# Third attention layer: the maxima of two heads taken in the two row halves of TensorE, with 4 + 2 banks instead of 3 + 3, all of the denominators added on GpSimd, masks built in the setup phase and first loads ordered by head

## The chip, the cores and the metric

One core of one Trainium2 chip runs the whole program. The metric is the device time of one launch in microseconds (us), the median of three runs. TensorE's clock has two levels, 1.2 and 2.4 GHz; the profile gives the share of the higher one that was granted.

## The reference

Four layers, each a cross attention and a feed-forward part, on 2048 tokens of 256 features against 1601 context tokens. The change lies in the first three attentions, mostly in the third (16 heads of 64):

```python
Q = split_heads(queries @ Wq.T + bq)      # [16 heads, 2048, 64]
K = split_heads(keys @ Wk.T + bk)         # [16 heads, 1601, 64]
V = split_heads(values @ Wv.T + bv)
e = jnp.einsum('bhmd,bhnd->bhmn', Q, K)
a = jax.nn.softmax(e, axis=-1)
O = jnp.einsum('bhmn,bhnd->bhmd', a, V)
```

The first layer (16 heads of 16) adds a padding mask and a causal mask to its scores; the second has 8 heads of 32. The number subtracted inside a softmax cancels, so it need not be the exact maximum.

## The kernel before

`attention` (L864) serves the first three layers under the names a0, a1 and a2. It runs a prologue phase (L1050) and then a loop (L1106) over pairs of groups of 4 heads. In the loop one **step** is one block of 512 queries of one group, 8 steps to an iteration, and one **turn** of a step is one block of 128 keys (13 turns; the last has 65 keys). a2 has four groups, so 16 steps.

Queries and keys are cut into 16-bit parts. In a2 (two fp16 parts, three products) the products are packed into two chunks along the 128 rows of the array: chunk 0 holds q0·k0 in rows 0 to 63 and q0·k1 in rows 64 to 127, chunk 1 holds q1·k0 in rows 0 to 63 and, in rows 64 to 66, minus the maximum in three parts against a constant.

The work of a step, by engine:

- **Scores** (TensorE, L1207): for each turn and head two products of 512 columns into one bank of a ring of `ST_N` = 3 banks. The wait at L1202 holds a score until the exponential that used its bank is done. ScalarE takes each bank with one `Exp` (L1340) into `e_st`, three turns deep.
- **Values** (TensorE, L1232): two calls a turn, one after score 2 and one after score 3, each with the two heads of a result bank side by side in the column halves of the array (fp32, so two passes). They belong to the turn before.
- **Maxima for the next step** (TensorE L1001, VectorE L1019): for each of 4 heads, 4 blocks of 128 queries and 4 chunks of keys (512, 512, 512 and 65 columns) one product over chunk 0, 64 tiles a step, in a ring of `SMAX_N` = 3 banks; VectorE reduces each tile to one column. The hand-written order puts one tile after each score and one more after values (L1287, L1295), six a turn, so the tiles are done in turn 10. In turn 11 the 64 columns are reduced, turned over by TensorE (L1009) and sent through DRAM into the query tile of the next step.
- **Denominators** (L1136): GpSimd adds three heads of each turn's exponentials into `acc` and VectorE adds the fourth. In turn 1 of the next step TensorE sums over the partitions (`sum_up`, L1246), into a bank of the score ring; ScalarE takes that out (L1321) and, in the turn before, the results (L1317).

Each engine's order is written out by hand, and a wait stands in front of the instruction that it holds. The prologue of each attention loads all keys and the first queries of a group (`load_k`, `load_q`), in the first layer also the padding rows, and computes the maxima of step 0; its TensorE waits for all of these loads (L1089, L1090). VectorE first fills the constant rows (L1098) and, in a0, six rows of the query tile (L1100), on which the query loads wait.

`setup` (L103) loads the inputs; `mask_tables` (L795) is a phase of its own between the projection and the attention of the first layer: it loads the mask words, cuts the padding row into three parts on VectorE and builds two triangles on GpSimd.

Of the kernel before, what the change touches and what calls it, by code (L numbers as in the profile page):

```python
# [21 lines left out]
P = 128  # L22
T = 2048
# [79 lines left out]
def setup(nc, C, A):  # L103

    with phase(nc, "loaded", "built", "cleared") as (block, loaded, built, cleared):
        @block.sync
        def _(sp):
            sp.dma_start(C.xT[:, :, :], A["xT"].rearrange("(c p) t -> p c t", p=P)).then_inc(loaded, 16)
            sp.dma_start(C.ctxT[:, :, 0:S], A["ctxT"].rearrange("(c p) t -> p c t", p=P)).then_inc(loaded, 16)
            sp.dma_start(C.gates[:, 0:4], A["g_xattn"].partition_broadcast(P)).then_inc(loaded, 16)  # L110
            sp.dma_start(C.gates[:, 4:8], A["g_ffn"].partition_broadcast(P)).then_inc(loaded, 16)
            sp.wait_ge(loaded, 64)

        @block.scalar
        def _(act):
            act.wait_ge(loaded, 64)
            act.activation(C.gates[:, :], C.gates[:, :], ACT.Tanh)

        @block.vector
        def _(dve):  # L120
            dve.memset(C.ctxT[:, :, S:T], 0.0)
            dve.memset(C.mean_w[:, :], 1.0 / D)
            dve.memset(C.ones32[:, :], 1.0)
            dve.memset(C.eps[:, :], LN_EPS)

        @block.gpsimd
        def _(pool):
            pool.memset(C.ident[:, :], 1.0).then_inc(cleared, 1)
            pool.memset(C.identb[:, :], 1.0).then_inc(cleared, 1)
            pool.memset(C.identh[:, :], 1.0).then_inc(cleared, 1)  # L130
            pool.memset(C.pick_block[:, :, :], 0.0).then_inc(cleared, 1)
            pool.wait_ge(cleared, 4)
            for m in (C.ident, C.identb, C.identh):
                pool.affine_select(out=m[:, :], in_=m[:, :], compare_op=ALU.is_equal, fill=0.0, base=0,
                                   pattern=[[-1, P]], channel_multiplier=1).then_inc(built, 1)

            pool.affine_select(out=C.pick_block[:, :, :], in_=C.pick_block[:, :, :], compare_op=ALU.not_equal,
                               fill=1.0, base=0, pattern=[[-32, TB], [0, P]], channel_multiplier=1).then_inc(built, 1)
# [652 lines left out]
class Masks:  # L791
    pass


def mask_tables(nc, C, A, held):  # L795


    M = Masks()

    def sb(name, shape, dt=F32):  # L800
        return tile(nc, held, name, shape, dt)

    M.pad_parts = sb("pad_parts", [P, 3, S], BF16)
    M.no_maxima = sb("no_maxima", [P, HG, TW], BF16)
    M.pad_col, M.pad_col2 = sb("pad_col", [P, KT]), sb("pad_col2", [P, KT])
    M.above = sb("above", [P, 3 * P + TW])
    M.below = sb("below", [P, P], BF16)
    M.neg_ident = sb("neg_ident", [P, 3, P], BF16)
    with ExitStack() as inner:
        row_i = tile(nc, inner, "row_i", [1, S], I32)  # L810
        pad_row, pad_left = tile(nc, inner, "pad_row", [1, S]), tile(nc, inner, "pad_left", [1, S])
        col_i = tile(nc, inner, "col_i", [P, KT], I32)
        with phase(nc, "ints_in", "step", "built") as (block, ints_in, step, built):
            mask = A["mask"]

            @block.sync
            def _(sp):
                sp.dma_start(row_i[:, :], mask.rearrange("(a s) -> a s", a=1)).then_inc(ints_in, 16)
                sp.wait_ge(step, 1)
                with nc.allow_non_contiguous_dma("1601 mask words, once"):  # L820
                    sp.dma_start(col_i[:, 0:KT - 1], mask[0:(KT - 1) * P].rearrange("(k p) -> p k", p=P)).then_inc(ints_in, 16)
                    sp.dma_start(col_i[0:KLAST, KT - 1:KT], mask[(KT - 1) * P:S].rearrange("(p k) -> p k", k=1)).then_inc(ints_in, 16)

            @block.vector
            def _(dve):
                dve.memset(col_i[:, :], 0).then_inc(step, 1)
                dve.wait_ge(ints_in, 48)
                dve.tensor_copy(pad_row[:, :], row_i[:, :]).then_inc(step, 1)
                dve.tensor_copy(M.pad_col[:, :], col_i[:, :]).then_inc(step, 1)
                dve.wait_ge(step, 3)  # L830

                dve.tensor_scalar(pad_row[:, :], pad_row[:, :], 1.0, NEG, ALU.subtract, ALU.mult).then_inc(step, 1)
                dve.tensor_scalar(M.pad_col[:, :], M.pad_col[:, :], 1.0, NEG, ALU.subtract, ALU.mult).then_inc(step, 1)
                dve.wait_ge(step, 5)
                dve.memset(M.no_maxima[:, :, :], 0.0)
                dve.tensor_copy(M.pad_parts[0:1, 0, :], pad_row[:, :]).then_inc(step, 1)
                dve.wait_ge(step, 6)
                dve.tensor_tensor(pad_left[:, :], pad_row[:, :], M.pad_parts[0:1, 0, :], ALU.subtract).then_inc(step, 1)
                dve.wait_ge(step, 7)
                dve.tensor_copy(M.pad_parts[0:1, 1, :], pad_left[:, :]).then_inc(step, 1)  # L840
                dve.wait_ge(step, 8)
                dve.tensor_tensor(M.pad_parts[0:1, 2, :], pad_left[:, :], M.pad_parts[0:1, 1, :], ALU.subtract)
                dve.tensor_scalar(M.pad_col2[:, :], M.pad_col[:, :], NEG, None, ALU.subtract)
                for n in range(3):
                    dve.tensor_scalar(M.neg_ident[:, n, :], C.identb[:, :], -NEG_PARTS[n], None, ALU.mult)

            @block.gpsimd
            def _(pool):
                pool.memset(M.above[:, :], 1.0).then_inc(built, 1)
                pool.memset(M.below[:, :], 1.0).then_inc(built, 1)  # L850
                pool.wait_ge(built, 2)

                pool.affine_select(out=M.above[:, :], in_=M.above[:, :], compare_op=ALU.is_gt, fill=0.0,
                                   base=-3 * P, pattern=[[1, 3 * P + TW]], channel_multiplier=-1).then_inc(built, 1)

                pool.wait_ge(built, 3)
                pool.tensor_scalar(M.above[:, :], M.above[:, :], -NEG, 0.0, ALU.mult, ALU.add)

                pool.affine_select(out=M.below[:, :], in_=M.below[:, :], compare_op=ALU.is_gt, fill=0.0,
                                   base=0, pattern=[[-1, P]], channel_multiplier=1).then_inc(built, 1)  # L860
    return M


def attention(nc, C, name, heads, dh, split, q_scr, k_scr, v_scr, m_scr, out, columns, masks=None,  # L864
# [17 lines left out]
    m_row, m_chunk = rows[-1], len(chunks) - 1  # L882
    pad_at = m_row + 3
    max_rows = rows[0] if masks is None else pad_at + 3
    assert m_row + 3 <= P and max_rows <= P
    wide = dh == 64
    pv_banks = 2 if wide else 1
    own_sum = columns == dh
    beside = wide
    taken = pv_banks + (1 if own_sum and not beside else 0)  # L890
    results = pv_banks + (1 if own_sum else 0)
    POOL_HEADS = 3
# [52 lines left out]
    with ExitStack() as held:  # L945
# [5 lines left out]
        v_st = sb("v_st", [P, 2, KT, HG, columns])  # L951
        e_st = sb("e_st", [P, E_SLOTS, HG, TW])
# [14 lines left out]
        def load_parts(sp, dst, src, side, g, cols, sem):  # L967

            for ch, pairs in enumerate(chunks):
                for n, pair in enumerate(pairs):  # L970
                    from_ = src[pair[side], bass.ds(g * (HG * dh), HG * dh), cols]
                    sp.dma_start(dst[n * dh:(n + 1) * dh, ch], from_.rearrange("(h d) t -> d h t", d=dh)).then_inc(sem, 16)

        def load_k(sp, slot, g, sem):
            load_parts(sp, k_st[:, slot], k_scr, 1, g, slice(0, S), sem)

# [17 lines left out]
        def scores_for_max(pe, s, at, u, c, smax_done, smax_ready):  # L994


            j, d = divmod(u, TB)
            count = ring_of_tile(at, u * KC + c)
            if count >= SMAX_N:
                pe.wait_ge(smax_done, count - SMAX_N + 1)  # L1000
            pe.matmul(C.ps[:, SMAX + count % SMAX_N, 0:chunk_cols(c)],  # L1001
                      q_st[0:max_rows, s % Q_SLOTS, 0, j, d * P:(d + 1) * P],
                      k_st[0:max_rows, s // TB % 2, 0, j, c * TW:c * TW + chunk_cols(c)],
                      start=True, stop=True).then_inc(smax_ready, 1)
# [45 lines left out]
        with phase(nc, "k_in", "q_in", "later_in", "m_out", "m_in", "smax_ready", "smax_done", "m_step", "mT_ready", "mrow_ready",  # L1050
# [37 lines left out]
            def _(pe):  # L1088
                pe.wait_ge(k_in, 16 * (n_prod + (0 if masks is None else 2 * 3)))  # L1089
                pe.wait_ge(q_in, 16 * q_loads)  # L1090
                for u in range(UNITS):
                    for c in range(KC):
                        scores_for_max(pe, 0, 0, u, c, smax_done, smax_ready)
# [1513 lines left out]
```

## Time and profile before

| what | value |
|---|---|
| median of three runs | 5430.07 us (5429.27 to 5433.93) |
| the profiled execution's own time | 5429.43 us |
| its span in the profile | 5427.7 us |
| granted clock over the span | 0.886 |
| TensorE / VectorE / ScalarE / GpSimd busy | 81% / 67% / 41% / 32% |

The profile shows one execution. A row of `lines` gives busy time, mean duration and the idle time before it; the timeline gives start, duration, engine, line and tiles, with the idle time and what ended it in brackets, and merges neighbours of one kind (x4). Matmuls are pipelined: a product's duration is longer than the distance to the next one's start, and it is these distances that count for TensorE.

### The profile page before, as it was taken

What the parts mean: (1) busy time and instruction counts of PE and PEld (TensorE: products, weight loads), DVE (VectorE), ACT (ScalarE), POOL (GpSimd) and SP (SyncE); (2) the same over time, 40 slices, a digit from 0 to 9 for tenths busy, and PEclk for the clock granted to TensorE, in tenths of its full rate; (3) what the DMA queues carried; (4) which work ended last, traced back from release to release, by engine and by line L of the source; (5) the groups of instructions that cost most, each with busy time, mean ns of one, the idle gap of its engine ahead of it and who ended that gap; (6) DMA issues with size and microseconds to landing.
All of it is one profiled execution on the core that took longest, in us unless ns stands there. A gap on an engine that the chain in (4) does not pass through costs nothing. (4 is left out here: it accounts for less than half of the span.)

```text
span 5427.7 us, 70923 instructions
## 1 busy us (share of the span) xinstructions
PE 4416.8 (81%) x26366; PEld 1862.8 (34%) x26378; DVE 3640.4 (67%) x5205; ACT 2201.7 (41%) x3349; POOL 1735.9 (32%) x1087
## 2 busy tenths in 40 slices
PE   5897997627899887797999899977996777677775
PEld 2232332313222235442222222234443444344443
DVE  6787787574777221246777677742227999799995
ACT  1676775202466422343555455521113333233331
POOL 0000000020000000003666566620005888688882
PEclk7899998869799898898999999988997877687777
DMA  4111010001200002233020202035001000000000
GB/s 127 27 29 20 19 31 26 0 0 57 43 16 8 22 4 93 92 142 83 20 51 20 51 21 51 20 130 78 23 2 33 9 6 9 9 8 6 9 6 21
DMA packets 198910, 193.57 MB, mean 36 GB/s; under 512 B 66603, under 2 KB 170475, under 8 KB 197944
## 3 DMA queue, kind: packets, MB, share of 16 engines
q1 hardware_dynamic: 194424, 180.86, 13.0%
q10 hardware_dynamic: 4160, 8.39, 0.4%
q8 instruction: 201, 3.29, 0.3%
q14 instruction: 125, 1.02, 0.1%
HBM read 122.71 MB, written 59.89 MB: 34 GB/s over the span
## 5 line engine op out<-in xcount | busy, mean ns | idle before, releaser
L1340 ACT ACTIVATE a2e_st<-ps,fp_cols 128x512 f32<-128x512 f32 (+1 forms) x832 | 534.0, 685 | 466.8 <-PE ps L1207 466.4
L2418 ACT ACTIVATE e_heads<-ps 128x1024 f32<-128x1024 f32 (+1 forms) x416 | 403.0, 1020 | 778.7 <-PE ps L2374 778.7
L1019 DVE TENSOR_REDUCE a2mx_part<-ps 128x1 f32<-128x512 f32 x1088 | 586.5, 569 | 186.6 <-PE ps L1001 185.7
L1136 POOL TENSOR_TENSOR a2acc<-a2acc,a2e_st 128x1536 f32<-128x1536 f32 (+1 forms) x176 | 619.8, 3521 | 263.0 <-ACT a2e_st L1340 260.7
L2471 POOL TENSOR_TENSOR sum_a<-e_heads 128x1024 f32<-128x1024 f32 (+1 forms) x208 | 489.1, 2351 | 545.4 <-ACT e_heads L2418 544.7
L2475 POOL TENSOR_TENSOR sum_a<-sum_a 128x512 f32<-128x512 f32 (+5 forms) x624 | 509.8, 817 | 48.9
L1207 PE MATMUL ps<-a2q_st,a2k_st 128*128 128x512 f16 (+3 forms) x1664 | 484.0, 383 | 14.3 <-issue 9.4
L1019 DVE TENSOR_REDUCE a0mx_part<-ps 128x1 f32<-128x512 f32 (+1 forms) x816 | 424.4, 565 | 102.3 <-PE ps L1001 98.6
L2454 DVE TENSOR_TENSOR e_heads<-e_heads,ps 128x2048 f32<-128x2048 f32 (+1 forms) x208 | 475.6, 2286 | 7.2
L2363 PE MATMUL ps<-q_heads,k_heads 96*128 96x128 bf16 (+1 forms) x3328 | 313.6, 254 | 195.9 <-ACT e_heads L2418 164.5
L1232 PE MATMUL ps<-a2e_st,a2v_st 128*64 128x512 f32 (+1 forms) x1664 | 448.8, 618 | 0.0
L1001 PE MATMUL ps<-a0k_st,a0q_st 102*128 102x512 bf16 x1088 | 355.7, 353 | 76.4 <-DMA a0q_st<-no_maxima 43.0
L2374 PE MATMUL ps<-max_top,neg_identb 128*128 128x512 bf16 (+1 forms) x832 | 296.0, 493 | 142.5 <-DVE max_top L2444 91.4
L1001 PE MATMUL ps<-a2k_st,a2q_st 128*128 128x512 f16 x1088 | 370.4, 346 | 34.1 <-DMA a2q_st<-scr_q 27.2
L2363 PEld LDWEIGHTS ps<-q_heads,k_heads 96*128 96x128 bf16 (+1 forms) x3328 | 237.8, 115 | 359.4 <-ACT e_heads L2418 312.3
L2433 DVE TENSOR_REDUCE max_top<-ps 128x128 bf16<-128x2048 f32 (+1 forms) x138 | 315.9, 2289 | 47.8 <-PE ps L2363 45.4
L1019 DVE TENSOR_REDUCE a1mx_part<-ps 128x1 f32<-128x512 f32 (+1 forms) x512 | 268.5, 569 | 96.0 <-PE ps L1001 90.9
L1207 PE MATMUL ps<-a0q_st,a0k_st 99*128 99x512 bf16 (+1 forms) x832 | 307.6, 390 | 26.1 <-issue 14.3
L416 POOL PARTITION_ALL_REDUCE fp_all<-fp_max x12 | 4.1, 388 | 1002.5 <-DVE fp_max L392 1002.5
L1340 ACT ACTIVATE a1e_st<-ps,fp_cols 128x512 f32<-128x512 f32 (+1 forms) x416 | 261.1, 686 | 129.6 <-PE ps L1207 128.8
L2386 PE MATMUL ps<-e_heads,v_heads 128*32 128x128 f32 x6656 | 294.7, 333 | 8.3 <-DVE e_heads L2454 8.3
L1342 ACT ACTIVATE a0e_st<-ps,pad_col 128x512 f32<-128x512 f32 x384 | 241.2, 687 | 102.0 <-PE ps L1207 101.1
(378 smaller groups left out, 6629.7 us busy)
## 6 DMA issues: line engine op xcount, KB each, us to landing
w<-in_L_ffn_w SPq DMA_DIRECT2D x16, 1024.0 KB, 7.4
a2q_st<-scr_q SPq DMA_DIRECT2D x54, 256.0 KB, 4.8
a2k_st<-scr_k SPq DMA_DIRECT2D x15, 800.5 KB, 11.2
a2v_st<-scr_v SPq DMA_DIRECT2D x5, 1664.0 KB, 18.8
scr_k<-k_part SPq DMA_DIRECT2D x32, 256.0 KB, 2.4
scr_q<-q_part SPq DMA_DIRECT2D x32, 256.0 KB, 2.4
scr_o<-a2on SPq DMA_DIRECT2D x32, 256.0 KB, 2.1
attended<-scr_o ACTq DMA_DIRECT2D x4, 2048.0 KB, 20.6
```

Of the source, the lines that this page charges most:

```text
L1001: pe.matmul(C.ps[:, SMAX + count % SMAX_N, 0:chunk_cols(c)], q_st[0:max_rows, s % Q_SLOTS, 0, j, d * P:(d + 1) * P], k_st[0:max_rows, s // ...
L1019: last = dve.tensor_reduce(to, src, AX.X, ALU.max)
L1136: eng.tensor_tensor(a, first, e_st[0:kw, t % E_SLOTS, heads_, :], ALU.add).then_inc(mine, 1)
L1207: last = pe.matmul(to, k_st[0:r, s // TB, ch, j, ks], q_st[0:r, s % Q_SLOTS, ch, j, :], start=ch == 0, stop=ch == m_chunk)
L1232: last = pe.matmul(C.ps[64 * (j % 2):64 * (j % 2) + 64, PV + n, :], v[:, j, :], e[:, j, :], **flags)
L1340: last = act.activation(to, src, ACT.Exp, scale=exp_scale[0:kw, :])
L2363: last = pe.matmul(to[:, i, :], k_st[0:R, h, kt * P:kt * P + kw], q_st[0:R, n % 2, h, :], start=i % HG == 0, stop=True, skip_group_check=True)
L2418: act.activation(e_st[0:kw, u % E_SLOTS, HP * half:HP * half + HP, :], half_unit(u, half), ACT.Exp).then_inc(exp_done, 1)
L2433: dve.tensor_reduce(m, all_heads(u), AX.XY, ALU.max).then_inc(max_done, 1)
L2454: dve.tensor_tensor(e, e, r, ALU.mult).then_inc(p_done, 1)
L2471: pool.tensor_tensor(a, e[:, 0:8, :], e[:, 8:16, :], ALU.add).then_inc(sum_step, 1)
L2475: pool.tensor_tensor(a[:, 0:n, :], a[:, 0:n, :], a[:, n:2 * n, :], ALU.add).then_inc(sum_step, 1)
```

## The change

For a2, `abreast` and `halves` are true. The maximum then uses q0·k0 alone. Head pairs (0, 1) and (2, 3) run side by side: the even head from rows 0 to 63 of chunk 0, the odd one from rows 64 to 127, where q0 already lies and where chunk 1's k0 is moved. Each of 32 **places** issues two products of 64 rows into two banks. Places stand after scores 1, 2 and 3 of a turn and not after score 0. The three maximum rows move to the top of chunk 1, whose rows 3 to 63 are set to zero, so its score product now has 128 rows. The banks become 4 + 2, and GpSimd adds all four heads. In a0 and a1 the loop keeps its order; their prologues, like a2's, wait for the loads of one head (in a2, of a pair) at a time. The masks move into `setup`.

```diff
+    abreast = wide
+    halves = abreast and wide
+    m_row = 0 if halves else rows[-1]
+    first_row = [P - dh if halves and ch == m_chunk else 0 for ch in range(len(chunks))]
+    contracted = [P if halves else r + (3 if ch == m_chunk else 0) for ch, r in enumerate(rows)]
...
-    SMAX, SMAX_N = 0, (PV + 1) // 2
+    SMAX, SMAX_N = 0, 4 if abreast else (PV + 1) // 2
     ST, ST_N = SMAX_N, PV - SMAX_N
...
+    TILES = [(a * ABREAST + side, d, c) for a in range(HG // ABREAST) for d in range(TB) for c in range(KC)
+             for side in range(ABREAST)]
...
+            last_of_place = ring_of_tile(at, place * ABREAST + ABREAST - 1)
+            if last_of_place >= SMAX_N:
+                pe.wait_ge(smax_done, last_of_place - SMAX_N + 1)
+            for side in range(ABREAST):
...
+                r = slice(side * dh, (side + 1) * dh) if abreast else slice(0, max_rows)
...
+                pe.matmul(C.ps[:, SMAX + ring_of_tile(at, t) % SMAX_N, 0:chunk_cols(c)],
+                          q_st[r, s % Q_SLOTS, 0, j, d * P:(d + 1) * P], keys[:, c * TW:c * TW + chunk_cols(c)],
+                          start=True, stop=True).then_inc(smax_ready, 1)
...
+                for j in range(HG):
+                    load_head(sp, k_st[:, 0], k_scr, 1, j, slice(0, S), head_in[j], 0)
+                    load_head(sp, q_st[:, 0], q_scr, 0, j, first, head_in[j], 0)
+                    if halves:
+                        load_head(sp, k_st[:, 0], k_scr, 1, j, slice(0, S), head_in[j], m_chunk)
...
+                    if masks is not None:
...
+                pe.wait_ge(units_set, 1)
+                for place in range(MAXIMA // ABREAST):
+                    if place % (TB * KC) == 0:
...
+                            pe.wait_ge(head_in[j], 16 * (head_loads + more_loads * (j % 2)))
...
-                dve.memset(k_st[m_row:m_row + 3, 0, m_chunk, :, :], split.unit).then_inc(ones_set, 1)
-                if masks is not None:
-                    dve.memset(q_st[m_row:pad_at + 3, :, m_chunk, :, :], 1.0).then_inc(ones_set, 1)
+                if halves:
+                    dve.memset(k_st[0:32, 0, m_chunk, :, :], split.unit)
+                    dve.memset(k_st[32:dh, 0, m_chunk, :, :], 0.0)
+                    dve.memset(q_st[0:dh, :, m_chunk, :, :], 0.0).then_inc(units_set, 1)
...
-                            accumulate(pool, s, kt, slice(0, POOL_HEADS), acc_pool)
+                            accumulate(pool, s, kt)
...
-                            next_one = maximum_tile(s, next_one, ahead)
+                            if j or not abreast:
+                                next_one = maximum_tile(s, next_one, ahead)
...
-                            if j in PIECES or j == 3:
+                            if (j in PIECES or j == 3) and not abreast:
                                 next_one = maximum_tile(s, next_one, ahead)
...
-                            accumulate(dve, s, ADD_AT.index(n) + 1, slice(POOL_HEADS, HG), acc_dve)
...
-        masks = mask_tables(nc, C, A, held)
+        masks = Masks(nc, kept)
+        setup(nc, C, A, masks)
```

In `setup` SyncE now issues the two gate loads and the mask row first, then `xT`, then the mask words by column, then `ctxT`; VectorE and GpSimd run what `mask_tables` ran, with one more VectorE memset (`with_padding`). In a0 each head's loads are 6 of keys, 6 of queries, 3 padding rows and 2 constant rows; the constant rows of the query tile come from `no_maxima` and `with_padding` by DMA, no longer from the memset at L1100.

## Rows read from the trace of the kernel before

**Rows 1.** The a2 loop (windows: stretch, length, PE, PEld, DVE, ACT, POOL busy, clock, DMA).

```profile
2497.60:3578.70 1081.10, 1057.12 (x4556) 312.17 (x4556) 802.79 (x1402) 560.96 (x866) 674.77 (x192) 0.99 0.15 36
```

**Rows 2.** Timeline inside one a2 turn: start, duration, engine, line, tiles.

```profile
3000.93 1.91 ACT L1340 ACTIVATE a2e_st<-ps,fp_cols 128x512 f32<-128x512 f32 x3 [2.13 <-PE ps L1207]
...
3001.30 0.38 PE L1001 MATMUL ps<-a2k_st,a2q_st 128*128 128x512 f16 x1
...
3001.52 0.59 PE L1207 MATMUL ps<-a2q_st,a2k_st 128*128 128x512 f16 x2
...
3001.95 0.38 PE L1001 MATMUL ps<-a2k_st,a2q_st 128*128 128x512 f16 x1
...
3002.26 1.08 PE L1232 MATMUL ps<-a2e_st,a2v_st 128*64 128x512 f32 x4
...
3003.27 0.20 PE L1001 MATMUL ps<-a2k_st,a2q_st 128*128 128x65 f16 x1
...
3003.31 0.60 PE L1207 MATMUL ps<-a2q_st,a2k_st 128*128 128x512 f16 x2
...
3003.95 0.69 ACT L1340 ACTIVATE a2e_st<-ps,fp_cols 128x512 f32<-128x512 f32 x1 [1.11 <-PE ps L1207]
```

**Rows 3.** Timeline of TensorE in that step: two products of full width, then a score.

```profile
3010.20 1.10 PE L1256 MATMUL ps<-a2r_sb,a2pick 128*128 128x512 f32 x2
3011.14 0.60 PE L1207 MATMUL ps<-a2q_st,a2k_st 128*128 128x512 f16 x2
```

**Rows 4.** Timeline of the a2 prologue: a reduction frees a bank, TensorE goes on.

```profile
2462.33 1.28 DVE L1019 TENSOR_REDUCE a2mx_part<-ps 128x1 f32<-128x512 f32 x2
...
2463.67 0.93 PE L1001 MATMUL ps<-a2k_st,a2q_st 128*128 128x512 f16 x3 [0.21 <-DVE a2mx_part L1019]
```

**Rows 5.** Timeline of turns 0 to 2 of an a2 step: taking out results and sums.

```profile
2567.83 1.08 PE L1232 MATMUL ps<-a2e_st,a2v_st 65*64 65x512 f32 x4
...
2568.95 1.02 ACT L1317 ACTIVATE a2o_sb<-ps 128x1024 f32<-128x1024 f32 x1 [0.55 <-PE ps L1232]
...
2573.92 1.06 PE L1246 MATMUL ps<-a2acc,ones 128*32 128x512 f32 x8
...
2574.92 0.20 PE L1001 MATMUL ps<-a2k_st,a2q_st 128*128 128x65 f16 x1
...
2575.05 0.60 ACT L1321 ACTIVATE a2o_sb<-ps 128x512 f32<-128x512 f32 x1 [1.56 <-PE ps L1246]
```

**Rows 6.** GpSimd's additions in the a2 loop (lines by form: busy, mean ns | idle before).

```profile
L1136 POOL TENSOR_TENSOR a2acc<-a2acc,a2e_st 128x1536 f32<-128x1536 f32 x160 | 558.3, 3489 | 260.7 <-ACT a2e_st L1340 260.7
```

**Rows 7.** Setup and mask phase (DMA issues, timeline, windows with the columns of rows 1).

```profile
xT<-in_xT SPq DMA_DIRECT2D x1, 2048.0 KB, 7.9
...
13.34 0.21 ACT L117 ACTIVATE gates<-gates 128x8 f32<-128x8 f32 x1 [11.25 <-DMA gates<-in_g_ffn]
...
84.72:98.06 13.34, 0.00 (x0) 0.00 (x0) 8.94 (x14) 0.00 (x0) 3.12 (x5) 0.50 0.07 1
...
90.62 0.91 DVE L835 MEMSET no_maxima<- 128x1024 uint32 x1 [0.28 <-DVE pad_col L833]
```

**Rows 8.** Timeline of the prologues of a0, a1 and a2 up to their first product.

```profile
106.58 6.88 DVE L1100 MEMSET a0q_st<- 6x8192 bf16 x1 [1.66 <-issue]
113.49 2.67 SPq L972 DMA_DIRECT2D a0q_st<-scr_q  x6
...
118.51 2.69 PE L1001 MATMUL ps<-a0k_st,a0q_st 102*128 102x512 bf16 x6 [42.99 <-DMA a0q_st<-no_maxima]
...
1359.76 5.39 DVE L1098 MEMSET a1k_st<- 3x6404 f16 x1 [6.21 <-issue]
...
1368.75 1.01 PE L1001 MATMUL ps<-a1k_st,a1q_st 96*128 96x512 f16 x2 [17.42 <-DMA a1q_st<-scr_qh]
...
2440.59 5.39 DVE L1098 MEMSET a2k_st<- 3x6404 f16 x1 [6.43 <-issue]
...
2459.11 1.44 PE L1001 MATMUL ps<-a2k_st,a2q_st 128*128 128x512 f16 x3 [27.16 <-DMA a2q_st<-scr_q]
```

More of the change, by code:

```diff
@@ L100, in bank @@
         return self.ps[:, b, :]
[L103 to L138, printed above, removed]
@@ new lines, with __init__, sb @@
+class Masks:
+    def __init__(self, nc, held):
+        def sb(name, shape, dt=F32):
+            return tile(nc, held, name, shape, dt)
+        self.pad_parts = sb("pad_parts", [P, 3, S], BF16)
+        self.no_maxima = sb("no_maxima", [P, HG, TW], BF16)
+        self.with_padding = sb("with_padding", [P, HG, TW], BF16)
+        self.pad_col, self.pad_col2 = sb("pad_col", [P, KT]), sb("pad_col2", [P, KT])
+        self.above = sb("above", [P, 3 * P + TW])
+        self.below = sb("below", [P, P], BF16)
+        self.neg_ident = sb("neg_ident", [P, 3, P], BF16)
@@ L788, in _ @@
                 Q.take_out_block(act, C, q_sems, TB - 1)
[L791 to L861, printed above, removed]
@@ L881, in attention @@
     rows = [len(c) * dh for c in chunks]
[L882 to L885, printed above, removed]
+    m_chunk = len(chunks) - 1
     wide = dh == 64
@@ L888, in attention @@
     own_sum = columns == dh
+    abreast = wide
[3 more added lines that the diff above has]
+    contracted = [P if halves else r + (3 if ch == m_chunk else 0) for ch, r in enumerate(rows)]
+    pad_at = m_row + 3
+    max_rows = rows[0] if masks is None else pad_at + 3
+    assert max(contracted) <= P and max_rows <= P
+    ABREAST = 2 if abreast else 1
+    k_loads = len(products) + (1 if abreast and not wide else 0)
     beside = wide
@@ L951, in attention @@
         v_st = sb("v_st", [P, 2, KT, HG, columns])
+        k_odd = sb("k_odd", [P, 2, HG // 2, S], split.dt) if abreast and not wide else None
         e_st = sb("e_st", [P, E_SLOTS, HG, TW])
@@ L1067, in _ @@
                 pool.wait_ge(cleared, 2)
[L1068 removed]
+                if halves:
+                    pool.memset(k_st[0:32, 1, m_chunk, :, :], split.unit)
+                    pool.memset(k_st[32:dh, 1, m_chunk, :, :], 0.0)
+                else:
+                    pool.memset(k_st[m_row:m_row + 3, 1, m_chunk, :, :], split.unit)
             @block.sync
             def _(sp):
[L1072 to L1078 removed]
@@ L1081, in _ @@
+                later = 0
+                for ch in range(1, len(chunks)):
+                    for j in range(HG):
+                        if not halves:
+                            load_head(sp, k_st[:, 0], k_scr, 1, j, slice(0, S), later_in, ch)
+                        load_head(sp, q_st[:, 0], q_scr, 0, j, first, later_in, ch)
+                        later += (1 if halves else 2) * len(chunks[ch])
                 load_q(sp, 1, 0, later_in)
                 load_v(sp, 0, 0, later_in)
+                later += q_loads + 1
@@ new lines, in _ @@
+                if masks is not None:
+                    for part in range(3):
+                        sp.dma_start(k_st[pad_at + part:pad_at + part + 1, 1, m_chunk, :, :],
+                                     masks.pad_parts[0:1, part:part + 1, :].to_broadcast([1, HG, S])).then_inc(later_in, 16)
+                    for slot in range(1, Q_SLOTS):
+                        sp.dma_start(q_st[pad_at:pad_at + 3, slot, m_chunk], masks.with_padding[0:3]).then_inc(later_in, 16)
+                    later += 3 + Q_SLOTS - 1
@@ L1083, in _ @@
+                sp.wait_ge(units_set, 1)
                 turn_in(sp, 0, 0, mrow_ready, m_out, m_in)
                 sp.wait_ge(m_in, 16)
-                sp.wait_ge(later_in, 16 * (q_loads + 1))
+                sp.wait_ge(later_in, 16 * later)
             @block.tensor
             def _(pe):
[L1089 to L1093, printed above, removed]
+                head_loads = 2 * len(chunks[0]) + (0 if masks is None else 5) + (len(chunks[m_chunk]) if halves else 0)
@@ L1094, in _ @@
+                more_loads = 1 if abreast and not wide else 0
+                pe.wait_ge(units_set, 1)
+                for place in range(MAXIMA // ABREAST):
+                    if place % (TB * KC) == 0:
+                        for side in range(ABREAST):
+                            j = TILES[place * ABREAST + side][0]
+                            pe.wait_ge(head_in[j], 16 * (head_loads + more_loads * (j % 2)))
+                    scores_for_max(pe, 0, 0, place, smax_done, smax_ready)
                 turn_maxima(pe, 0, m_step, mT_ready)
@@ L2584, in flamingo_kernel @@
         W = scratch(nc)
-        setup(nc, C, A)
         for stage in STAGES:
```

195 lines of the change are left out of this document (135 added, 60 removed).

## The prediction

> **What bounds it now.** I first read the a2 loop as one stretch [rows 1]: TensorE is busy 1057 of 1081 us at 0.99 of the clock, VectorE 803, GpSimd 675, ScalarE 561. Busy is a weak sign for pipelined products, so I then read the distances between starts in the timeline of a turn [rows 2]. There TensorE never waits: a tile of a maximum is followed after 0.22 us by a score (3001.30 to 3001.52), a score and a tile take 0.43 + 0.22 between them, a tile of 65 columns 0.04 (3003.27 to 3003.31). TensorE's order is the bound; what other engines gain in this loop is worth nothing by itself. 16 steps in 1081 us are 67.6 us each.
>
> One more thing is to be seen there. Where the array changes from full width to values in column halves, the next start comes after 0.31 us instead of 0.22 (3001.95 to 3002.26): 0.09 more. On the way back, the last of the four passes starts 1.08 - 0.59 = 0.49 after the first and the tile after it at 1.01, so 0.52 later; two products of full width (one record of 0.59 after the other) are left after 0.94 - (1.10 - 0.59) = 0.43 [rows 3]. Again 0.09. **A change of the array's shape costs 0.09 us each way.**
>
> **The a2 loop, part by part (per step).**
> (a) Pairs. 64 tiles of which 16 are short cost 48 x 0.22 + 16 x 0.04 = 11.2 us now. If the two halves run at the same time, 32 places cost half: **-5.6 us**. Column halves do run so: four passes of 0.43 each, two heads of two, take 1.01 in all [rows 2]. No row shows row halves.
> (b) Shapes. Each place puts the array into row halves and back. A place after score 1 adds two changes (11 such places), one after score 2 or 3 adds one, as values follow and cost their change today (11 and 10). 43 changes; the bounds are 0 (a change between row shapes is free) and about twice the value measured (0.19, if the two weight loads of a pair queue behind the drain). I take the nearest row, 0.09: **+3.9 us**. The Trainium skill ("TensorEngine Tiling (Array Packing)", Tiling Modes, Key Properties) says that changing the mode, not just the tile, drains TensorE; by it row halves pay like column halves, which is the sum with +3.9, and against it stands only the sum with 0. The rows agree for columns; no row here shows it for rows.
> (c) Two score banks. Scores 0 and 1 now stand back to back, and score 2 needs the bank of score 0. That is free after 0.60 (score) + 0.04 (to ScalarE's start, 3003.31 to 3003.95) + 0.69 (exponential) [rows 2] + 0.06 (end of a reduction at 2463.61 to TensorE's next start, [rows 4]) = 1.39 us after score 0 began. By the order alone it would start at 0.43 + 0.43 + 0.09 + 0.22 + 0.09 = 1.26 with a full place between, 1.08 with a short one, 0.86 with none. Waits of 0.13, 0.31 and 0.53, in 8, 3 and 2 turns: 3.0 us. Turn 1: the results' copy of 1.02 us starts 0.04 after values end, that is 0.11 into score 0 [rows 5], and pushes the exponential back by 0.5, less the 0.1 by which ScalarE's instructions overlap (three in 1.91): +0.4. Turn 2: `sum_up` holds one of the two banks until ScalarE's 0.60 us copy, which starts 1.13 after it [rows 5], and score 0 starts 0.99 after it; score 1 comes at 0.80 instead of 0.43, while score 2's 0.13 falls away: +0.24. Together **+3.7 us**. Today the bank asked for is three scores back, and the timeline has no such wait. Behind the waiting score stands all of TensorE's queue.
> (d) GpSimd. An addition of three heads takes 3.49 us [rows 6], of four 4/3 of that, 4.65; twelve and the wait for `sum_up` fit into 13 turns of 5.2 (55.8 of 67.6). Each is done before the turn three later wants its slot, and `sum_up` stands two turns after the last exponentials: 0. Cover gone: from some 5.4 us an addition on, `sum_up` would wait.
> (e) VectorE loses its addition and does reductions alone; it was not the bound: 0. Score products of 128 rows instead of 67: in [rows 2] both products of a score follow each other at 0.22 and columns set that: 0.
> Sum: -5.6 + 3.9 + 3.7 = **+2.0 us a step, +32 us** in 16 steps.
>
> **Setup and prologues.** The mask phase of 13.3 us goes [rows 7]. In `setup` the mask words by column stand behind `xT`, now the fourth issue (three of 0.5 us later than 0.8): 2.3 + 7.9 to land [rows 7], and about 1 more. Then VectorE's chain of 8.9 - 0.9 us (the busy time less the memset of `no_maxima`, which now runs in the wait) ends near 19.2, where the last load came at 13.3. **-7** (bounds: -3, if the mask words queue behind `ctxT` too for part of its time, to -9).
> a0: the query loads waited for a memset of 6.9 us, and 19 loads came before the first product at 118.5, 2.4 us after the six query loads were issued [rows 8]. Now the first head needs 17 issues of 0.45 us (2.67 for six), from the phase's start at 98.1 on, and to land the same 2.4 or, as the keys' rows are longer, some 3: 109. After that VectorE sets the pace as before: the next head's 7.7 us of issues are less than its 16 reductions, 12 of them at 0.64 [rows 4], some 8.5. The loads put behind (queries of step 1, values, paddings of the other slots, 14 issues) end near 135, before the maxima turn. **-9** (-6 to -11).
> a1: TensorE waited for loads until 1368.75; now the memset ends at 1365.15 [rows 8]: **-3.5** (0 to -4).
> a2: VectorE's three memsets come first: 5.39, then two of zeros, which by [rows 7] run as uint32 at 0.89 ns a word (3202 and 4096 words): 2440.6 + 11.9 = 2452.5 against 2459.1 [rows 8]; the first pair's loads, half of those that ended at 2459.1 after 20 us, should be there by then. **-6.5** (-0.8, if zeros run by element, to -8).
> Sum **-26** (-10 to -32).
>
> **Total.** 5429.4 (the profiled execution's own time, 0.6 under the median) + 32 - 26 = 5435.4; against the median **5436 us**. About 0.2%, 11 us, is what a measurement here can tell from none.
>
> **Rivals.**
> 1. *Faster: changes into row halves are free.* For it: no row shows such a change, and only the column split changes where results leave the array. Against: both changes of shape that the trace has cost the same. Then (b) is 0, but score 2 is ready sooner and waits 0.31, 0.49, 0.53 in the same 8, 3 and 2 turns: 5.0, + 0.4 + 0.06 = 5.5. A step changes by -0.1: 5430 - 2 - 26 = **5402**. Chance 0.27.
> 2. *Slower: the two halves run one after the other*, the pair doing nothing that it says. Then (a) is 0, score 2 waits less (0, 0.27 and 0.53 in 8, 3 and 2 turns: 1.9, + 0.4 + 0.37), and a step gains 3.9 + 2.7 = 6.6: 5430 + 106 - 26 = **5510**. It decides from the point where a step loses over 26/16 = 1.6 us. For it: nothing but that no row shows the halves; against: the column halves. Chance 0.14. The Trainium skill ("TensorE: Matmul & The Clock Gate", Measured speedup vs the span model) gives 3.07 for four row tiles of 512 columns, that is 77%; as an estimate from that page a pair would save 35% instead of 50%, and the sum would be some 27 us higher, inside the forecast's own range; no row here shows it.
> 3. *GpSimd becomes the bound* at over 5.4 us an addition, each 0.1 us more costing 12 x 0.1 a step: at 6 us +7 a step, **5540**. Against: VectorE, which shared its operands, leaves. Chance 0.03.
>
> **Chances.** The forecast's own case has 0.56. With a change of shape at 0.05 its step is +0.5 (5412), at 0.19 it is +4.6 (5478). Of the 0.56, 0.11 lies over 0.2% faster, 0.27 within, 0.18 slower. With the rivals: faster 0.11 + 0.27 = 0.38, same 0.27, slower 0.18 + 0.14 + 0.03 = 0.35. The range takes in rival 1 with a prologue gain a little above mine and stops short of rival 2: 5394 to 5500, 0.2 left out. The likeliest case's own range is 5412 to 5478.
>
> **What would show it.** In the timeline of an a2 turn: the two products of a place starting within 0.01 us of each other (rival 2: 0.22 apart); 0.31 from score to place and from place to score (rival 1: 0.22); score 2 starting 1.39 after score 0, with ScalarE's exponential as the releaser; steps of 69.6 us instead of 67.6. GpSimd's additions at 4.65 us with idle time left before them. The first products about 16, 20 and 30 us earlier in a0, a1 and a2, apart from what the loops change, and no mask phase near 85. I would be wrong if the steps are shorter than before, if `sum_up` waits for GpSimd, or if the first place of a2 waits for loads.

## The result and the profile after

The changed kernel takes 5456.13 us (median of 5 runs, 5451.15 to 5463.48) against 5430.69 of the kernel before (5 runs): ratio 1.0048, 95% interval 1.0036 to 1.0059. It is slower by half a per cent. The profiled execution took 5453.3 us, with a span of 5451.6 us and 0.886 of the clock as before; the spans differ by 23.9 us.

Where they lie, read from the first and last products of each stage in the two traces:

| stage | before | after | difference | predicted |
|---|---|---|---|---|
| up to a0's phase (setup, masks) | 98.1 | 91.8 | -6.3 | -7 |
| a0's prologue, up to the first score | 58.9 | 51.9 | -7.1 | -9 |
| a1's prologue | 49.2 | 46.1 | -3.1 | -3.5 |
| a2's prologue | 58.4 | 59.8 | +1.3 | -6.5 |
| a2's loop, first score to last | 1074.2 | 1112.7 | +38.5 | +32 |
| all the rest | | | +0.6 | 0 |

The rest is not at rest by itself: the stretch from a0's end to a1's phase, whose code is the same, is 2.8 us longer and the stretch behind a2's loop 3.1 shorter.

The a2 loop as one stretch, for [rows 1] (same columns):

```profile
2486.00:3599.00 1113.00, 1054.57 (x4536) 258.43 (x4536) 612.01 (x1210) 576.09 (x863) 861.83 (x191) 0.99 0.15 34
```

VectorE is busy 191 us less than in [rows 1] and GpSimd 187 us more, and TensorE's order, now with waits in it, still sets the time. For [rows 2], two turns in TensorE's timeline:

```profile
2929.53 0.61 PE L1256 MATMUL ps<-a2q_st,a2k_st 128*128 128x512 f16 x2
2930.07 0.39 PE L1015 MATMUL ps<-a2k_st,a2q_st 64*128 64x512 f16 x2
2930.39 1.08 PE L1281 MATMUL ps<-a2e_st,a2v_st 128*64 128x512 f32 x4
2931.40 1.04 PE L1256 MATMUL ps<-a2q_st,a2k_st 128*128 128x512 f16 x4
2932.37 0.39 PE L1015 MATMUL ps<-a2k_st,a2q_st 64*128 64x512 f16 x2
2932.87 0.60 PE L1256 MATMUL ps<-a2q_st,a2k_st 128*128 128x512 f16 x2
...
2942.58 1.04 PE L1256 MATMUL ps<-a2q_st,a2k_st 128*128 128x512 f16 x4
2943.55 0.21 PE L1015 MATMUL ps<-a2k_st,a2q_st 64*128 64x65 f16 x2
2944.05 0.61 PE L1256 MATMUL ps<-a2q_st,a2k_st 128*128 128x512 f16 x2 [0.29 <-ACT a2e_st L1387]
```

A place (two products, "x2") lasts 0.39 us, one full product 0.38 in [rows 2]; the starts of its two records are 3 ns apart. Values begin 0.32 after it. Over the whole loop a place starts 0.311 after the product ahead of it, and a score 0.319 after a place where it doesn't wait: 0.09 to 0.10 more than the 0.22 between products of one shape, for a change of shape. The third score of a turn starts 1.47 after the first (2931.40 to 2932.87), and 1.47 again behind a short place (2942.58 to 2944.05), where the trace names the exponential as the releaser. A step is 68.59 us from one L1022 to the next; it was 65.72, **+2.87** where +2.0 was predicted. (The prediction's 67.6 is the loop's length by 16, with the stretch between the two iterations in it.)

GpSimd and VectorE, in the page's costliest groups, for [rows 6]:

```profile
L1185 POOL TENSOR_TENSOR a2acc<-a2acc,a2e_st 128x2048 f32<-128x2048 f32 (+1 forms) x176 | 795.0, 4517 | 108.9 <-ACT a2e_st L1387 102.3
L1034 DVE TENSOR_REDUCE a2mx_part<-ps 128x1 f32<-128x512 f32 (+1 forms) x1088 | 556.5, 565 | 423.8 <-PE ps L1015 423.6
```

An addition of four heads takes 4.52 us and GpSimd still idles. `sum_up` waits for GpSimd only between the two iterations, 2.79 us where it was 2.05. The a2 prologue, VectorE and then TensorE, for [rows 8]:

```profile
2427.75 5.39 DVE L1146 MEMSET a2k_st<- 32x6404 f16 x1 [6.95 <-issue]
2434.52 5.39 DVE L1147 MEMSET a2k_st<- 32x6404 f16 x1 [1.37 <-issue]
2440.80 3.47 DVE L1148 MEMSET a2q_st<- 64x4096 uint32 x1 [0.89 <-issue]
...
2444.33 1.03 PE L1015 MATMUL ps<-a2k_st,a2q_st 64*128 64x512 f16 x4 [25.74 <-DVE a2q_st L1148]
```

The second memset ran by the element, with gaps of 1.37 and 0.89 around it, and the first product starts 18.0 us into the phase (which begins at 2426.4). The forecast of 2452.5 was 13.3 us into a phase that began at 2439.2. From there the maxima of step 0 take 36.4 us, where they took 33.3.

### The profile page after: what moved, and what is told of

Read it like the earlier page. It is cut to its first block and busy times, and to the rows that moved or that the text cites. A ratio compares the mean times of both kernels' runs of the same rounds, so it can differ in the third digit from the quotient of the medians.

```text
span 5451.6 us, 70421 instructions
## 1 busy us (share of the span) xinstructions
PE 4412.3 (81%) x26366; PEld 1805.9 (33%) x26378; DVE 3454.7 (63%) x5015; ACT 2218.7 (41%) x3349; POOL 1934.0 (35%) x1088
## 5 line engine op out<-in xcount | busy, mean ns | idle before, releaser
L1185 POOL TENSOR_TENSOR a2acc<-a2acc,a2e_st 128x2048 f32<-128x2048 f32 (+1 forms) x176 | 795.0, 4517 | 108.9 <-ACT a2e_st L1387 102.3
L1034 DVE TENSOR_REDUCE a2mx_part<-ps 128x1 f32<-128x512 f32 (+1 forms) x1088 | 556.5, 565 | 423.8 <-PE ps L1015 423.6
L1387 ACT ACTIVATE a2e_st<-ps,fp_cols 128x512 f32<-128x512 f32 (+1 forms) x832 | 551.4, 685 | 483.4 <-PE ps L1256 460.5
L1256 PE MATMUL ps<-a2q_st,a2k_st 128*128 128x512 f16 (+1 forms) x1664 | 477.0, 386 | 56.3 <-ACT a2e_st L1387 28.0
```

The lines of the kernel that those rows point to most:

```text
L1034: last = dve.tensor_reduce(to, src, AX.X, ALU.max)
L1185: pool.tensor_tensor(a, first, e_st[0:kw, t % E_SLOTS, :, :], ALU.add).then_inc(acc_pool, 1)
L1256: last = pe.matmul(to, k_st[0:r, s // TB, ch, j, ks], q_st[0:r, s % Q_SLOTS, ch, j, :], start=ch == 0, stop=ch == m_chunk)
L1387: last = act.activation(to, src, ACT.Exp, scale=exp_scale[0:kw, :])
```

## The experiments

Line numbers below are those of the changed kernel. All stand against the kernel before at 5429 to 5430 us. Where no number of runs is given, there was one. Steps are counted from one L1022 to the next, and a loop from its first score to its last.

**Pairs off.**

```diff
-    abreast = wide
+    abreast = False
```

> The changed kernel with the pairs alone undone: one tile of a maximum at a time over 128 rows, 3 + 3 banks, places as before; GpSimd still adds all four heads, and masks and prologues stay as changed. My theory (the loop's loss comes from pairs and banks, and GpSimd's longer additions cost nothing): a2 steps of 65.7 us again, additions at 4.52 us with idle time before them, a2's first product some 13 us sooner after its phase begins than in the kernel before, total about 5401 us (5396 to 5408). Rival (GpSimd's additions are the loss): steps stay near 68.6 us and the total near 5440.

5412.0 us (7 runs), ratio 0.9968 (0.9957 to 0.9980). Steps are 65.72 again, and GpSimd adds all four heads all the same. Against the changed kernel a2's loop is 30.5 us shorter (1082.2 to 1112.7) and its prologue 13.7 (46.1 to 59.8; the first product comes 6.9 us into the phase): the pairs, with their banks and constants, are the whole loss, some 44 us. Against the kernel before, setup and prologues are the whole gain, 30 us. GpSimd's additions are a loss: a2's loop is 8.0 us longer than the kernel before's (1082.2 to 1074.2), and the total is 4 us above the expected range. Of the 8.0, 2.8 lie between the iterations, where `sum_up` waits 3.73 us for GpSimd instead of 2.05. The rest lies in the first step of each iteration: VectorE's last step on the maxima (L1058, L1043 in the kernel before) is held beside an addition, and TensorE stands for it, 3.83 us where it had stood 2.76. Behind the first of these stands it was granted 0.50 of the clock for 4 us, and 1.00 in the kernel before. GpSimd and VectorE, in the kernel before and in this run:

```profile
2552.76 3.42 POOL L1136 TENSOR_TENSOR a2acc<-a2acc,a2e_st 128x1536 f32<-128x1536 f32 x1 [1.47 <-ACT a2e_st L1340]
...
2552.90 3.32 DVE L1043 TENSOR_TENSOR a2m_parts<-a2mrest,a2m_parts 128x16 f16<-128x16 f32 x1
...
2521.26 4.49 POOL L1185 TENSOR_TENSOR a2acc<-a2acc,a2e_st 128x2048 f32<-128x2048 f32 x1 [0.39 <-ACT a2e_st L1387]
...
2521.36 4.42 DVE L1058 TENSOR_TENSOR a2m_parts<-a2mrest,a2m_parts 128x16 f16<-128x16 f32 x1
```

That comes up again below.

**One head at a time, over 64 rows** (pairs off; the maxima's products read rows 0 to 63 alone).

```diff
-                r = ... if abreast else slice(0, max_rows)
+                r = ... if abreast else slice(0, dh if wide else max_rows)
```

> As e1, but the tile of a maximum contracts rows 0 to 63 alone (the maxima then use q0 k0 only), still one at a time in 3 + 3 banks. It prices a change of the array's shape by itself: 8 more changes in a turn with six tiles, 85 a step. My theory (0.094 us each): steps of 65.7 + 8.0 = 73.7 us, total some 128 us over e1. Rival (row halves are entered for nothing): steps as in e1, 65.7 us, same total.

5575.39 us; steps of 74.57, 8.85 more than over 128 rows, which is 0.104 for each of 85 changes. TensorE's timeline, a score, a tile and a score:

```profile
2901.37 0.61 PE L1256 MATMUL ps<-a2q_st,a2k_st 128*128 128x512 f16 x2
2901.91 0.39 PE L1015 MATMUL ps<-a2k_st,a2q_st 64*128 64x512 f16 x1
2902.23 0.61 PE L1256 MATMUL ps<-a2q_st,a2k_st 128*128 128x512 f16 x2
```

A tile starts 0.312 after a score's last product instead of 0.218, the score after it 0.319 later, and that score's second product 0.227 after its first instead of 0.215. The change of shape costs about the same for rows as for columns; rival 1 falls.

**Three banks and three.**

```diff
-    SMAX, SMAX_N = 0, 4 if abreast else (PV + 1) // 2
+    SMAX, SMAX_N = 0, (PV + 1) // 2
```

> The changed kernel with 3 + 3 banks instead of 4 + 2. My theory (score 2 waits for the exponential of score 0 because only two banks are left): those waits vanish, but a pair now waits for the first reduction of the pair before it, some 0.35 to 0.4 us at the place after score 2; steps between 67.5 and 68.5 us. Rival (the loss lies in the changes of shape or in slower score products of 128 rows, not in the banks): no place waits and the steps stay at 68.6 us with the same distances.

5445.12 us; steps of 67.29, just under the expected 67.5. TensorE's timeline of a turn, scores 0 and 1, a place, score 2 and the next place:

```profile
2903.10 1.04 PE L1256 MATMUL ps<-a2q_st,a2k_st 128*128 128x512 f16 x4
2904.07 0.39 PE L1015 MATMUL ps<-a2k_st,a2q_st 64*128 64x512 f16 x2
2904.39 0.61 PE L1256 MATMUL ps<-a2q_st,a2k_st 128*128 128x512 f16 x2
2905.24 0.20 PE L1015 MATMUL ps<-a2k_st,a2q_st 64*128 64x65 f16 x2 [0.24 <-DVE a2mx_part L1034]
```

No score waits any more (0.320 behind a full place, 0.134 behind a short one): score 2 starts 1.29 after score 0, and 1.11 with a short place between, where the changed kernel has 1.47 in both. Places now wait some 0.3 us for VectorE's reductions in one slot of the turn.

**Values after score 1**, so that something long stands between the scores 0 and 2.

```diff
-    PIECES = {..., 2: {2: 0, 3: 1}, ...}[taken]
+    PIECES = {..., 2: {1: 0, 3: 1} if abreast else {2: 0, 3: 1}, ...}[taken]
```

> The changed kernel with the first values of a turn moved from behind score 2 to behind score 1, so that 1.3 us stand between scores 1 and 2. Number of pairs, banks and changes of shape as in the changed kernel. My theory: no score waits for its bank any more except score 1 after the sums (0.4 us a step); steps of 65.7 - 5.5 + 4.1 + 0.4 = 64.7 us, that is 3.9 less than the changed kernel and 1 less than the kernel before; total about 5394 us. Rival (the wait only moves to another score or to VectorE): steps of 67 us or more.

5412.38 us (6 runs), ratio 0.9971 (0.9958 to 0.9983); steps of 65.22. No score waits any more but score 1 behind the sums in turn 2, which starts 0.79 after score 0 instead of 0.44, as expected. So 3.4 us of a step were waits for score banks, and 0.34 of them are left: together 3.7, which is term (c) as it was forecast. The step is 0.5 over the expectation and the total 18: in the first step of each iteration L1058 is held 4.37 us beside an addition, and TensorE stands 3.84 for it.

**A pair on the same rows.**

```diff
-                r = slice(side * dh, (side + 1) * dh) if abreast else slice(0, max_rows)
+                r = slice(0, dh) if abreast else slice(0, max_rows)
-                if side:
+                if side and not wide:
```

> After, but both products of a pair contract the same rows, 0:64, so that they can't run side by side; the number of changes of shape, the banks and the places stay. (The second head's maxima are then taken of the first head's rows of queries with its own keys' place taken from the lower rows.) Theory, pairs are truly concurrent: a pair costs one product more, 32 in a step; the second products add 5.5 to 7.0 us, of which the wait of score 2 covers some 1.6, so a step is 72.5 to 74 us against 68.6, and the sixteen steps some 62 to 86 us longer: about 5520 to 5545 us. Rival, the two products of a pair share the array's time already and only start together: the step stays near 68.6 us and the time near 5456 us.

5516.42 us, 4 under the expected range; steps of 72.60, within it. TensorE's timeline of a turn:

```profile
2931.27 1.04 PE L1256 MATMUL ps<-a2q_st,a2k_st 128*128 128x512 f16 x4
2932.24 0.60 PE L1015 MATMUL ps<-a2k_st,a2q_st 64*128 64x512 f16 x2
2932.78 0.61 PE L1256 MATMUL ps<-a2q_st,a2k_st 128*128 128x512 f16 x2
2933.32 0.60 PE L1015 MATMUL ps<-a2k_st,a2q_st 64*128 64x512 f16 x2
2933.85 1.08 PE L1281 MATMUL ps<-a2e_st,a2v_st 128*64 128x512 f32 x4
```

The second product now starts 0.226 after the first, and values 0.53 after the place began, instead of 0.32. Running side by side is worth 0.22 a place; rival 2 falls. Score 2 stands 1.51 after score 0: here the product covers the wait.

**Places gathered beside the values**: on top of values after score 1, one place after score 1 and two after score 3.

```diff
-                            if j or not abreast:
+                            for _ in range(((0, 1, 0, 2) if abreast else (1, 1, 1, 1))[j]):
                                 next_one = maximum_tile(s, next_one, ahead)
```

> After, with value products after scores 1 and 3 and with a turn's three places next to them: one after score 1, two after score 3, none between scores 0 and 1 or 2 and 3. Extra changes of shape per turn fall from four to two or fewer. Theory, pairs give back 5.5 us a step and what was lost are the changes of shape at 0.094 to 0.10 us each and the waits for banks: a step is 62.5 to 63.5 us against 65.2 with the value products after 1 and three single places, and 5373 to 5390 us in all. Rival, two places next to each other wait for VectorE to give back the four banks of maxima (two reductions of some 0.52 us for every place): the second place would then wait up to 0.6 us a turn, a step stays at 64.5 to 65.5 us and the time near 5405 to 5415 us.

5476.86 us (4 runs), ratio 1.0088 (1.0071 to 1.0104): slower, and neither theory had it. A step is about 70.0 us. VectorE's timeline at the end of the maxima, GpSimd's and TensorE's behind it:

```profile
2606.53 0.22 DVE L1049 TENSOR_REDUCE a2mx<-a2mx_part 128x16 f32<-128x64 f32 x1
2606.78 0.17 DVE L1051 TENSOR_SCALAR a2m_parts<-a2mx 128x16 f16<-128x16 f32 x1
2606.99 4.45 DVE L1053 SCALAR_TENSOR_TENSOR a2mrest<-a2mx,a2m_parts 128x16 f32<-128x16 f32 x1
...
2606.91 4.50 POOL L1185 TENSOR_TENSOR a2acc<-a2acc,a2e_st 128x2048 f32<-128x2048 f32 x1 [1.22 <-ACT a2e_st L1387]
...
2611.91 0.24 PE L1022 MATMUL ps<-identh,a2m_parts 128*48 128x128 f16 x1 [4.26 <-DVE a2m_parts L1058]
```

And the stretches around it (columns of [rows 1]):

```profile
2604.00:2607.00 3.00, 3.00 (x14) 0.71 (x14) 2.05 (x7) 1.88 (x4) 1.78 (x2) 1.00 0.00 0
2607.00:2612.00 5.00, 0.74 (x5) 0.20 (x3) 4.79 (x3) 0.69 (x1) 4.41 (x1) 1.00 0.00 0
2612.00:2615.00 3.00, 3.00 (x8) 0.55 (x9) 0.22 (x1) 0.69 (x1) 0.00 (x0) 0.57 0.03 7
```

VectorE's L1053, 16 columns wide, takes 174 to 177 ns in the runs above; here it takes 4.45 us and ends 31 ns after GpSimd's addition. In 16 of 16 steps it began 75 to 79 ns behind one. TensorE stands for 4.3 us, and is granted 0.57 of the clock in the 3 us behind that. The new order had moved the end of the maxima into an addition. The Trainium skill ("SBUF — State Buffer", Who interferes with whom) has the rule: a VectorE instruction with two inputs in SBUF contends with a GpSimd instruction that reads SBUF; the ports that they share are an exclusive lock, and the order of issue decides which of them waits. The trace agrees, with 4452 ns against 174. The traces of the other runs fit too: in the kernel before, L1043 began 5 to 11 ns ahead of an addition in 14 of 16 steps and lasted 174 to 177 ns; in the other two it began 131 ns behind one and lasted 3.32 us. In every run, each held step ends within 40 ns of the addition's end.

**Constants by GpSimd**: as the run before; the three memsets of slot 0 move to GpSimd, and TensorE, whose products of halves read none of those rows, no longer waits for them.

```diff
-                    dve.memset(k_st[32:dh, 0, m_chunk, :, :], 0.0)
+                    pool.memset(k_st[32:dh, 0, m_chunk, :, :], 0.0).then_inc(cleared, 1)
...
-                pe.wait_ge(units_set, 1)
+                if not halves:
+                    pe.wait_ge(units_set, 1)
```

> As the run with gathered places, with the third layer's constants of slot 0 (ones, zeros of keys, zeros of queries: 14.3 us of VectorE and its gaps) written by GpSimd, and TensorE's wait for them before the first product dropped, since the products of halves read none of these rows. Theory, VectorE's three memsets held the first reductions, and so the products, back: the first product of the third layer's prologue starts 7 to 11 us after the phase's start instead of 18, and the time is 7 to 10 us below the run with gathered places. Rival, the first product waits for the first head's loads until then anyway: it starts at 15 to 18 us and the time is within 3 us.

5466.99 us (4 runs), ratio 1.0073 (1.0056 to 1.0089), 9.9 less, as the theory had it. The first product of a2 starts 9.3 us into its phase, and the prologue takes 51.1 us instead of 59.8.

**Issues by ScalarE**: as the run before, with the five mask transfers of each head issued by ScalarE in the prologue instead of by SyncE.

```diff
-                            sp.dma_start(k_st[pad_at + part:pad_at + part + 1, 0, m_chunk, j, :],
+                            act.dma_start(k_st[pad_at + part:pad_at + part + 1, 0, m_chunk, j, :],
                                          masks.pad_parts[0:1, part, :]).then_inc(head_in[j], 16)
...
```

> As the run before it (constants by GpSimd), with the five mask transfers of each head in the first two layers' prologues issued by ScalarE, which idles there, instead of SyncE. Theory, after the change the first layer's prologue is bound by SyncE's issues (a head every 8.9 us, 3.4 us of them for masks): heads come every 5.5 us, VectorE's sixteen reductions of 0.52 us become the bound, the maxima of the first layer take 33 us again instead of 36.4 and begin some 3 us sooner, so that its prologue is 5 to 7 us shorter, the second layer's 2 to 4 us; the time is 5 to 10 us below the run before. Rival, the transfers themselves are late (small rows), whoever issues them: no more than 2 us.

5469.24 us (4 runs; 5464.98 to 5472.64): no gain in the total. In the trace the products of a0's heads start 7.5 to 7.8 us apart instead of 8.9, its maxima take 33.2 us instead of 36.4, as the theory had it, and its prologue is 3.3 us shorter where 5 to 7 was expected; a1's, which has no mask transfers, is the same. The 3.3 us are lost in the swing of stages that were not touched (a0's loop alone took 2.8 more). So the theory holds for a0's pace, and its price of 5 to 10 us is wrong.

**Turning the maxima a turn later**, on top of gathered places and constants by GpSimd.

```diff
-    TURN_AT = 11
+    TURN_AT = 12 if halves else 11
```

> As the run with gathered places and constants by GpSimd, with the turning of the maxima (TensorE's product L1022, which waits for VectorE's last step on them) one turn later in the third layer, 12 instead of 11. In the run with gathered places VectorE's step L1053 began 0.08 us behind a GpSimd addition in 16 of 16 steps, lasted 4452 ns instead of 174 and ended with it; TensorE stood 4.3 us for it and was granted half its clock behind that. Theory, this one stall is what made that run slow: one turn (4.9 us) later the product finds its operand all but ready, a step falls from 70.0 to 63.3 to 64.2 us, and the time is 5360 to 5378 us; L1053 still lasts 4.45 us. Rival, the rows of maxima then arrive too late for the next step (they take 4.3 us from the copy to their landing, and 5 us are left): each step starts 0.5 to 2 us late, TensorE stands at its start instead, and the time is 5385 to 5410 us.

5468.95 us (4 runs), ratio 1.0069 (1.0052 to 1.0086): both fall. VectorE's timeline, and GpSimd's:

```profile
2600.10 4.47 DVE L1053 SCALAR_TENSOR_TENSOR a2mrest<-a2mx,a2m_parts 128x16 f32<-128x16 f32 x1
2604.61 0.17 DVE L1056 CAST a2m_parts<-a2mrest 128x16 f16<-128x16 f32 x1
2604.82 4.39 DVE L1058 TENSOR_TENSOR a2m_parts<-a2mrest,a2m_parts 128x16 f16<-128x16 f32 x1
...
2600.03 9.15 POOL L1187 TENSOR_TENSOR a2acc<-a2acc,a2e_st 128x2048 f32<-128x2048 f32 x2 [1.22 <-ACT a2e_st L1389]
```

While TensorE doesn't stand, the exponentials don't either, and GpSimd's next addition follows at once: now L1058, also of two inputs, is held 4.39 us by it, in 16 of 16 steps. TensorE waits 4.5 us a turn later.

**Two places, then one**: as the run with constants by GpSimd, `(0, 2, 0, 1)` instead of `(0, 1, 0, 2)`.

> As the run with gathered places and constants by GpSimd, with two places after score 1 and one after score 3 instead of one and two. The maxima of a step are then done some 2 us sooner, and the five short steps of VectorE on them fall ahead of GpSimd's next addition or into the gap of about 1 us before it; changes of shape are as many. Theory, L1053 lasts 174 ns again in most steps, TensorE doesn't stand for L1022, a step is 63.3 to 64.2 us and the time 5360 to 5378 us. Rival, gathered places wait for the banks of maxima in any order (two places at once need all four): a step stays over 65 us and the time over 5395 us.

5388.4 us (4 runs), ratio **0.9918** (0.9902 to 0.9935). Steps of 63.62; VectorE and GpSimd:

```profile
2664.47 0.17 DVE L1051 TENSOR_SCALAR a2m_parts<-a2mx 128x16 f16<-128x16 f32 x1
2664.68 0.17 DVE L1053 SCALAR_TENSOR_TENSOR a2mrest<-a2mx,a2m_parts 128x16 f32<-128x16 f32 x1
2664.89 0.17 DVE L1056 CAST a2m_parts<-a2mrest 128x16 f16<-128x16 f32 x1
2665.09 0.17 DVE L1058 TENSOR_TENSOR a2m_parts<-a2mrest,a2m_parts 128x16 f16<-128x16 f32 x1
...
2655.33 9.18 POOL L1187 TENSOR_TENSOR a2acc<-a2acc,a2e_st 128x2048 f32<-128x2048 f32 x2 [1.07 <-ACT a2e_st L1389]
2665.55 13.86 POOL L1187 TENSOR_TENSOR a2acc<-a2acc,a2e_st 128x2048 f32<-128x2048 f32 x3 [1.04 <-ACT a2e_st L1389]
```

The short steps lie in the gap between two additions (2664.51 to 2665.55). In 2 of 16 steps, the first of each iteration, they still meet one: L1056, a cast, is held 4.39 us there, a step with one input, and TensorE stands 4.26. The step came as expected, the total 10 us above: against the run with constants by GpSimd, a2's loop lost 87 us (1133.8 to 1046.8), and a0's untouched loop took 6.8 more. It is 42 us under the kernel before and 68 under the changed one.

## Why the prediction was right, and where it was not

The sign of the sum was right and its size too small: +6 predicted against the profiled execution's own time, +23.9 measured. 5456 lies in the range (5394 to 5500) and in the likeliest case's own (5412 to 5478), but +6 was within the 11 us that the prediction called not to be told from none, and a time more than 0.2% slower had 0.35 of its chances. The 17.9 us are two terms, 6.5 in the loop and 10.8 in setup and prologues, and 0.6 of other stages.

- **(a) held; (b) held in kind and was sized too small.** Halves run at the same time (3 ns apart; 0.226 when forced onto the same rows). A change of shape costs 0.104 by the run over 64 rows, not the 0.09 of the rows: besides 0.09 into the halves and 0.10 out of them, the start after that comes 0.012 later. 43 changes are then 4.5 us a step instead of 3.9, 0.6 of the 0.87 that lacked. The other 0.3, in (a) and (c), was not told apart. The Trainium skill ("TensorEngine Tiling (Array Packing)", Tiling Modes, Key Properties), weighed in the prediction, says that a change of the mode drains TensorE; the trace agrees for rows in that a start behind the change comes after 0.311 us instead of 0.218.
- **(c) came to its sum by parts that were off, and that is luck.** "1.39 us after score 0" was put together from 0.60, 0.04, 0.69 and 0.06; the trace has 1.46 to 1.48 whatever stands between, but for turns 1 and 2, and which of the terms is short by the 0.07 was not told apart. The order, too, takes longer than forecast: 1.29 instead of 1.26 with a full place, 1.11 instead of 1.08 with a short one. So score 2 waits 0.17 and 0.36 instead of 0.13 and 0.31. Against that, 0.53 stood for two turns without a place, and in one of them, turn 11, L1022 stands between scores 0 and 1, so that score 2 waits 0.32. Together a step's waits are 3.7 us by the run with values after score 1 and 3.9 against three banks and three; 3.7 was forecast.
- **The loop as a whole** lost 6.5 more than forecast and not the 14 of 16 steps, mostly because in two steps of the kernel before TensorE had stood 2.76 us for VectorE's last step on the maxima (held 3.3 us beside an addition of GpSimd) and was granted 0.59 of the clock in the 4.2 us behind one of them; in the changed kernel it stands so in none. "There TensorE never waits" was read from one turn, and the prediction had no term for this. The change escaped it by luck of its timing.
- **(d), (e) held for most of the loop**: 4.52 us an addition (4.65 forecast), not the bound; only between the iterations does `sum_up` wait for GpSimd, 0.7 us longer than before, which (d) had at 0; products of 128 rows follow each other at 0.215 to 0.227, as those of 67 did. But rival 3 looked for GpSimd's harm in `sum_up` alone; that an addition holds VectorE's short steps, and so L1022, was in no case. Its 5540 doesn't follow from its own figures either: 12 x 0.6 a step on top of 5436 is about 5550.
- **Prologues**: "zeros run as uint32" failed for the zeros of keys: 5.39 us instead of 2.85 (one difference from the zeros of queries, which did, is rows of 1601 elements, an odd number; that this is the reason wasn't tried). With 2.3 us of gaps between memsets this is the 4.7 by which a2's first product came later in its phase than forecast; the bound "by element" stood there and would have been the better value. The other 3.1 us are the pairs' rate over four banks, which the prediction hadn't priced (step 0's maxima take 36.4 us, and 33.9 with pairs off). In a0 the first product came 10.1 us into its phase instead of 20.4, better than forecast, but "VectorE sets the pace as before" was wrong: heads came every 8.9 us, at SyncE's pace. SyncE's queue in a0's prologue (start, duration, queue):

```profile
91.83 2.67 SPq L977 DMA_DIRECT2D a0k_st<-scr_k  x6
94.54 2.73 SPq L977 DMA_DIRECT2D a0q_st<-scr_q  x6
97.31 1.95 SPq L1103 DMA_DIRECT2D a0k_st<-pad_parts  x3
99.31 0.73 SPq L1105 DMA_DIRECT2D a0q_st<-no_maxima  x1
100.08 0.66 SPq L1106 DMA_DIRECT2D a0q_st<-with_padding  x1
100.78 2.73 SPq L977 DMA_DIRECT2D a0k_st<-scr_k  x6
```

The prediction counted 7.7 us a head at 0.45 an issue; the five mask transfers took 3.47 us, 0.69 each.

## What to carry to other kernels

Splitting a product into row halves pays only where the array already changes its shape: a place among full-width products paid two changes, 0.21 us, for the 0.22 that its pair saved; two places beside values pay one more change between them. Fewer banks for a ring mean that the consumer's whole latency (1.47 us here) must be filled by the order of the products in between. And a long GpSimd addition can hold a short VectorE step on a critical chain (here steps with two inputs, a cast, and for part of it a step with a scalar): look at where such steps fall in its cadence whenever an order changes.

## What was not expected of the hardware

A VectorE step of 174 ns took 4.45 us when it began 75 to 79 ns behind the start of a GpSimd addition, in 16 of 16 steps; one that began 5 to 11 ns ahead of an addition took 174 to 177. Which it was, in all steps but the first of an iteration, hung on shifts of a few hundred ns in the order. VectorE's reductions out of PSUM ran beside the additions without loss (the longest 694 ns beside one, 693 clear of them). A standstill of TensorE of 4.3 us was followed by 3 us at 0.57 of the clock.
